# Two-layer graph convolution on one core: 42 of 49 output groups written during the second layer

**Profile.** How to read it: one execution, slowest core, us unless ns; L and a number is a source line. 1 busy time by engine, 2 the same in 40 slices (tenths; PEclk the granted TensorE clock), 3 DMA queues, 4 the chain that set the end, 5 groups by cost and what they waited for, 6 DMA issues and landing times.

```text
span 1351.4 us, 43198 instructions
## 1 busy us (share of the span) xinstructions
PE 1099.8 (81%) x11036; PEld 951.6 (70%) x11036; DVE 1172.2 (87%) x3228; ACT 989.6 (73%) x3140; POOL 844.9 (63%) x869
## 2 busy tenths in 40 slices
PE   0699999999999999985776999999999999997000
PEld 0577777777877888864665888888888888886000
DVE  6699999999999999999993888888888888888665
ACT  4888888888888887736884777777888988997000
POOL 5777777776666676506776777777777777770000
PEclk9999999999999999997997999999999999999555
DMA  4444444444444444404665333333333333330999
GB/s 95 91 98 102 96 95 96 100 96 94 90 93 91 93 96 92 85 9 178 250 249 149 79 79 81 78 77 81 77 79 79 78 79 82 76 73 25 244 255 238
DMA packets 272219, 145.23 MB, mean 107 GB/s; under 512 B 189361, under 2 KB 240689, under 8 KB 272148
## 3 DMA queue, kind: packets, MB, share of 16 engines
q1 hardware_dynamic: 244292, 118.02, 32.6%
q0 software_dynamic: 25088, 25.74, 12.3%
q10 hardware_dynamic: 2768, 0.62, 0.2%
HBM read 104.55 MB, written 38.89 MB: 106 GB/s over the span
## 4 chain that ended last, share of the span: by engine, by line
DVE 23%; issue 22%; PE 21%; POOL 12%; ACT 7%; DMA 7%; DVEq 5%; SPq 1%; ACTq 0%; POOLq 0%
PE ps_y L518 14%; POOL rows L455 11%; DMA out<-dense 6%; DVE msg L811 5%; PE ps_w L534 4%; DVE acc L860 4%; DVE masked L796 3%; DVE hot L832 3%; PE ps_t L507 2%; ACT twice L643 2%; ACT scratch L625 2%; DVE sums L958 1%; DVEq L876 1%; ACT scratch L610 1%; DVE low L822 1%
## 5 line engine op out<-in xcount | busy, mean ns | idle before, releaser
L518 PE MATMUL ps_y<-w,masked 128*128 128x256 f32 x3136 | 723.5, 384 | 24.5 <-DVE msg L811 22.2
L518 PEld LDWEIGHTS ps_y<-w,masked 128*128 128x128 f32 x3136 | 584.6, 191 | 117.5 <-DVE msg L811 42.0
L455 POOL DMA_INDIRECT rows<-in_x,idx x392 | 383.2, 977 | 174.0 <-issue 130.2
L455 POOL DMA_INDIRECT rows<-h_dram,idx x392 | 374.0, 954 | 124.1 <-issue 118.3
L860 DVE TENSOR_TENSOR acc<-ps_w,acc 128x128 f32 (+2 forms) x784 | 265.1, 338 | 37.0 <-PE ps_w L534 13.8
L811 DVE COPY_PREDICATED msg<-sel,ps_y 128x256 f32<-128x256 uint8 x588 | 258.6, 440 | 40.1 <-DVE msg L811 24.7
L796 DVE TENSOR_TENSOR masked<-ps_t,mask 128x512 f32<-128x512 f32 x392 | 268.0, 685 | 24.7 <-PE ps_t L507 22.6
L534 PE MATMUL ps_w<-msg,hot 128*128 128x64 bf16 x2176 | 214.8, 193 | 8.0 <-DVE acc L860 8.0
L643 ACT ACTIVATE twice<-rows,shift,rstd 128x128 f32<-128x128 f32 x392 | 161.5, 482 | 73.7 <-DVE shift L787 71.2
L534 PE MATMUL ps_w<-low,hot 128*128 128x64 bf16 x2176 | 214.7, 193 | 0.0
L534 PE MATMUL ps_w<-rest,hot 128*128 128x64 bf16 x2176 | 214.5, 193 | 0.0
(11 more groups left out here) (78 smaller groups left out, 1087.4 us busy)
## 6 DMA issues: line engine op xcount, KB each, us to landing
mask<-mask_dram SPq DMA_DIRECT2D x784, 64.0 KB
x_dram<-acc SPq DMA_DIRECT2D x49, 256.0 KB, 2.1
h_dram<-shown SPq DMA_DIRECT2D x49, 256.0 KB, 2.0
dense<-x_dram SPq DMA_DIRECT2D x49, 256.0 KB, 3.0
x_part<-in_x SPq DMA_DIRECT2D x97, 128.0 KB
out<-dense SPq DMA_DIRECT2D x48, 256.0 KB, 3.3
rows<-in_x,idx POOLq DMA_INDIRECT x392
rows<-h_dram,idx POOLq DMA_INDIRECT x392
```

The lines of the kernel that those rows point to most:

```text
L455: nc.gpsimd.indirect_dma_start(out=rows[:, s.u, t], out_offset=None, in_=table, in_offset=bass.IndirectOffsetOnAxis(ap=idx[:, s.u, t:t + 1 ...
L518: mm = pe.matmul(ps_y[s.u % 2][:, t].rearrange("e b o -> e (b o)"), masked[:, s.u % 2, p, t * P:t * P + P], weights(p), start=(p == 0), st ...
```

**Timings so far.**

| what | value |
|---|---|
| time, median of 3 runs | 1351.28 us (1350.82 to 1353.94) |
| profiled execution: time / span | 1353.19 us / 1351.4 us |
| PE busy | 1099.8 us (81%) |
| DVE busy | 1172.2 us (87%) |
| ACT busy | 989.6 us (73%) |
| POOL busy | 844.9 us (63%) |
| DMA, mean over the span | 107 GB/s, 145.23 MB |

**Computes.**

```python
h = relu(layernorm(x))
msg = h[src] @ W0[edge_type]                       # 16 relations
x1 = x + segment_sum(msg, dst)
h = relu(layernorm(x1))
W = einsum('rb,bio->rio', comp1, V1)
agg = segment_sum(h[src] @ W[edge_type], dst)
out = x1 + relu(agg + bias + h @ loop_weight)
```

**Patch.** The groups of the output follow the node order, and so do the sorted edges; once the second layer's steps have passed a group, nothing more is added to it. From turn 6, 20, 10 or 20 on, by the step's place in the ring of four (`SHOWS_FROM`; a turn is four steps), a step of the second layer also finishes one group: SyncE loads its x1 six steps after the step's own loads begin, VectorE does one operation (max with zero, plus x1), and SyncE stores it. 42 groups go that way. The x1 of the other seven is loaded early in the second layer into buffers that are free by then, and these seven are summed behind the layer and stored by ScalarE's DMA queue.

The bias is no longer added in the closing stage. It is split into three 16-bit parts that add up to it exactly, laid out on three partitions, and one 16-bit product per group puts it into PSUM in the middle stage, before the four products of `h @ loop_weight` that accumulate on it. VectorE prepares these parts, and a check of the data that decides whether the second layer needs one more pass, ahead of the first layer. The updates of `rel` and `off` move from the end of a layer's pass to its start, and the semaphore for gathered rows is split in two halves of two tiles.

```diff
+SHOWS_FROM = (6, 20, 10, 20)
+SHOW_CUTS = tuple(sorted({*SHOWS_FROM, *CUTS}))
...
+            def last_loads(s):
...
+                if s.fixed and first <= s.n < first + len(last_x1):
+                    n = SHOWN + s.n - first
+                    sp.dma_start(last_x1[s.n - first], x1_dram[:, n * NG * D:(n + 1) * NG * D]).then_inc(l_x1_in, 16)
+            def show_loads(w):
+                if shows(w):
+                    if not w.fixed or w.turn > SHOWS_FROM[w.u]:
+                        sp.wait_ge(f_out[w.u], place_uses(w) * 16)
+                        sp.sem_inc(held["sp"], 1)
+                    sp.dma_start(dense[:, w.u], x1_dram[:, bass.ds(shown_before(w) * (NG * D), NG * D)]
+                                 ).then_inc(f_x1_in[w.u], 16)
+            def show_stores(w):
+                if shows(w):
+                    sp.wait_ge(f_sum, shown_before(w) + (1 + w.past * SHOWN))
+                    sp.sem_inc(held["sp"], 1)
+                    tiles = dense[:, w.u].rearrange("p (t d) -> p t d", d=D)
+                    sp.dma_start(group_dram(out, shown_before(w)), tiles).then_inc(f_out[w.u], 16)
...
+                    if layer == 1:
+                        last_loads(s)
+                        show_loads(s.back(SHOW_LOAD_LAG))
...
+                    if layer == 1:
+                        show_stores(s.back(SHOW_STORE_LAG))
...
+                    pe.matmul(loops(b).rearrange("n j m -> n (j m)"), part_rows[:],
+                              bias_parts[:].rearrange("k t o -> k (t o)"), start=True, stop=False)
                     for j in range(NG // 2):
                         mm = pe.matmul(loops(b)[:, j], hT_sb[:, b.u, j * P:j * P + P],
-                                       loopw[:].rearrange("k a o -> k (a o)"), start=True, stop=True)
+                                       loopw[:].rearrange("k a o -> k (a o)"), start=False, stop=j == NG // 2 - 1)
...
+                def show(w):
+                    dve.wait_ge(L.added, w.count(each=T))
+                    dve.wait_ge(f_x1_in[w.u], (place_uses(w) + 1) * 16)
+                    tiles = dense[:, w.u]
+                    dve.scalar_tensor_tensor(tiles, acc[:, bass.ds(shown_before(w) * (NG * D), NG * D)], 0.0, tiles,
+                                             ALU.max, ALU.add).then_inc(f_sum, 1)
...
                     if lm:
                         choose(picked, 1)
+                    if layer == 1 and shows(s.back(L.add_lag)):
+                        show(s.back(L.add_lag))
...
-            def last(s):
-                if s.live:
-                    part = acc_tiles[:, bass.ds(s.n * NG, NG)]
-                    dve.tensor_tensor(part, part, bias[:].unsqueeze(1).broadcast_to([P, NG, D]),
-                                      ALU.add).then_inc(f_bias, 1)
...
+            for j, x1 in enumerate(last_x1):
+                columns = slice((SHOWN + j) * NG * D, (SHOWN + j + 1) * NG * D)
+                dve.scalar_tensor_tensor(x1, acc[:, columns], 0.0, x1, ALU.max, ALU.add).then_inc(l_sum, 1)
```

More of the change, by code:

```diff
@@ L74, in window, with shows, shown_before @@
     return next(w for first, w in reversed(WINDOWS) if n >= first)
+def shows(s):
+    return s.live and s.least >= SHOWS_FROM[s.u]
+def shown_before(s):
+    if not isinstance(s.turn, int):
+        return sum((s.turn - f if s.least >= f else 0) + (u < s.u and s.least >= f) for u, f in enumerate(SHOWS_FROM))
+    return sum(max(0, s.turn - f + (u < s.u)) for u, f in enumerate(SHOWS_FROM))
 def pipeline(eng, total, lags, step, past=0, head=1, cuts=()):
@@ L169, in two_layer_rgcn @@
         bias = sb("bias", [P, D])
+        bias_rest = sb("bias_rest", [P, D])
+        bias_parts = sb("bias_parts", [P, NG, D], BF16)
+        part_rows = sb("part_rows", [P, P], BF16)
+        reach = sb("reach", [1, ET], I32)
+        passes1 = sb("passes1", [P, 1], I32)
         idx = sb("idx", [P, RING, T], I32)
@@ L199, in two_layer_rgcn @@
         hT_sb = masked[:].rearrange("p i q e -> p (i q) e")
+        last_x1 = [shown[:, r] for r in range(RING)]
+        last_x1 += [x_part[:, 2 * r:2 * r + 2].rearrange("p i t d -> p (i t d)") for r in range(2)]
+        last_x1 += [w0[:].rearrange("k p b o -> k (p b o)")]
         ps_t = [psum(f"ps_t{i}", [P, T * P]) for i in range(2)]
@@ L206, in two_layer_rgcn @@
         const_in = sem("const_in")
+        bias_made = sem("bias_made")
         edges_in = sem("edges_in")
@@ L226, in __init__ @@
                 s.sel_in = [sem(f"sel_in{n}{i}") for i in range(RING)]
-                s.rows_in = [sem(f"rows_in{n}{i}") for i in range(RING)]
+                s.rows_in = [[sem(f"rows_in{n}{i}{h}") for h in range(2)] for i in range(RING)]
                 s.total_done = sem(f"total_done{n}")
@@ L277, in two_layer_rgcn @@
         f_x1_in = [sem(f"f_x1_in{i}") for i in range(RING)]
-        f_bias = sem("f_bias")
         f_sum = sem("f_sum")
         f_out = [sem(f"f_out{i}") for i in range(RING)]
+        l_x1_in = sem("l_x1_in")
+        l_sum = sem("l_sum")
+        l_out = sem("l_out")
+        reach_made = sem("reach_made")
         quads_by_window = [n for n, _ in WINDOWS] + [QUADS]
+        MOVES = 2 * len(WINDOWS)
         edge_tiles_by_window = [(T * n, T * quads_by_window[i + 1], w) for i, (n, w) in enumerate(WINDOWS)]
         acc_tiles = acc[:].rearrange("p (t d) -> p t d", d=D)
+        quads = [Step(n // RING, n % RING, QUADS) for n in range(QUADS)]
+        SHOWN = sum(shows(q) for q in quads)
+        shown_by_place = [sum(shows(q) for q in quads[u::RING]) for u in range(RING)]
+        assert GROUPS - SHOWN == len(last_x1)
+        lowest = [NG * shown_before(q) for q in quads]
+        REACHES = len(set(lowest))
         HT_LAG, ACC_LAG = 4, 6
+        SHOW_LOAD_LAG, SHOW_STORE_LAG = 6, 9
+        LAST_STORES = len(last_x1) + 1
         X_LAG = 4
@@ L298, in loops, with load_passes @@
             return ps_y[s.u % 2][:, 0:2].rearrange("n t b o -> n (t b o)").rearrange("n (j m) -> n j m", m=2 * D)
-        def load_passes(eng, kind):
-            return nc.values_load(passes[0:1, 0:1], engines=[kind], min_val=1, max_val=-(-NT // WINDOWS[0][1]),
+        def load_passes(eng, kind, layer):
+            count = passes1 if layer else passes
+            return nc.values_load(count[0:1, 0:1], engines=[kind], min_val=1, max_val=-(-NT // WINDOWS[0][1]) + layer,
                                   skip_runtime_bounds_check_because="a span of node tiles over WIN")
@@ L305, in high, with place_uses @@
             return words.bitcast(BF16).rearrange("... (d two) -> ... d two", two=2)[..., 1]
+        def place_uses(w):
+            return w.turn - SHOWS_FROM[w.u] + w.past * shown_by_place[w.u]
         def group_dram(table, n):
@@ L339, in x_load @@
                     sp.dma_start(x_part[0:NR, s.u, NF % T], x[NF * P:N, :]).then_inc(L.x_tail, 16)
+            def last_loads(s):
+                first = RING * SHOWS_FROM[0]
+                if s.fixed and s.n == first:
+                    for u in range(RING):
+                        sp.wait_ge(m_x1_out[u], 16 * ((GROUPS - u + RING - 1) // RING))
+                        sp.wait_ge(m_h_out[u], 16 * ((GROUPS - u + RING - 1) // RING))
+                    sp.wait_ge(m_acc, GROUPS)
+                if s.fixed and first <= s.n < first + len(last_x1):
[14 more added lines that the diff above has]
+                    sp.dma_start(group_dram(out, shown_before(w)), tiles).then_inc(f_out[w.u], 16)
             def edge_loads(L, layer, index):
-                passes_r = load_passes(sp, mybir.EngineType.SP)
+                passes_r = load_passes(sp, mybir.EngineType.SP, layer)
                 def step(s):
@@ L346, in step @@
                         if s.had(RING):
-                            sp.wait_ge(L.rows_in[s.u], s.uses(16 * T, ago=1))
-                            sp.sem_inc(held["sp"], 1)
+                            for h in range(2):
+                                sp.wait_ge(L.rows_in[s.u][h], s.uses(8 * T, ago=1))
+                                sp.sem_inc(held["sp"], 1)
                         sp.dma_start(idx[:, s.u], index[:, bass.ds(s.n * T, T)]).then_inc(L.idx_in[s.u], 16)
@@ L371, in step @@
                         sp.dma_start(sel[:, c.u], is_b[:, bass.ds(c.n * T, T)]).then_inc(L.sel_in[c.u], 16)
+                    if layer == 1:
+                        show_stores(s.back(SHOW_STORE_LAG))
                 with sp.Fori(0, passes_r) as k:
                     pass_start(sp, L, k)
-                    pipeline(sp, QUADS, L.turn_lag + 1, step, k, head=L.head)
+                    pipeline(sp, QUADS, SHOW_STORE_LAG if layer else L.turn_lag + 1, step, k, head=L.head,
+                             cuts=SHOW_CUTS if layer else ())
+                    if layer == 1:
+                        for u in range(RING):
+                            sp.wait_ge(f_out[u], (k + 1) * (16 * shown_by_place[u]))
+                            sp.sem_inc(held["sp"], 1)
```

(81 more changed lines are left out.)

**After the run.** The edit saved 6.0% of the run time.

The changed kernel takes 1271.07 us (median of 4 runs, 1268.6 to 1272.27) against 1351.78 us of the kernel before in the same comparison; the ratio is 0.9399, with a 95% interval of 0.938 to 0.9417. The profiled execution has a span of 1270.0 us, against 1351.4.

What follows compares the result with a forecast made beforehand. The prediction took DMA to bound the closing stage and TensorE the second layer. From 1351.3 us it took 93 off the end, added 10 for the second layer and 5 for preparation: 1273 us, range 1262 to 1289.

Steps and rivals of the forecast that it cites:

- The closing stage: Behind the second layer, DMA sets the 105 us; seven sums and stores stay, 12 us, taking 93 us off.
- The cost in the second layer: Second layer: of 29 us of VectorE sums, a third, 10 us, shows as TensorE delay and contention with gathers.
- the bad case: Second layer: x1's load and the sum exposed at each of 42 places, 159 us, giving 1422 us; slower: 0.03.
- The preparation: Ahead of the first layer: some 17 more small VectorE operations and six moved there, counted as 5 us.
- The bias product: Middle stage, taken to be paced by VectorE: the added bias product was counted as nothing.

**Why the prediction was right.**

Predicted were 1273 us, in a range of 1262 to 1289; the kernel took 1271.07 us. The main cause of the gain is that the closing stage, set by DMA but for 2 us at most, lost 42 of its 49 loads and stores to a layer that TensorE bounds: from the last add into `acc` to the end it took 105.0 us before and 12.4 us after, 92.6 us less. The stages ahead of it gave back 11.2 us, and -92.6 + 11.2 = -81.4 us is the difference of the two traces.

- **The closing stage: right.** The forecast was 12 us for seven sums and stores, and so 93 us off; it is 12.4 and 92.6. That DMA set the stage was shown by a run with the bias product but all transfers in place: VectorE lost its 49 adds of 33.5 us, the DMA share stayed at 0.97, the stage took 102.9 us against 105.0, and the kernel 1349.79 us against 1351.29.
- **The cost in the second layer: right in size, wrong in its cause.** 10 us were forecast as a third of VectorE's 29 us of sums showing as delay, with contention of the gathers; the layer became 8.7 us longer. The sums cost 1.7 us: with them left out the kernel took 1262.87 us, with them 1264.56 (both with SyncE's steps written out). The larger part, 6.2 us of the layer in the traces, is SyncE's issuing. In its loop over registers a pair of steps with one load and one store of the output takes it 11.0 us, where TensorE needs 10.0; it lives off its lead from step 52 to about 64, and then each of the sums up to step 80 waits for its x1 (8 waits, 6.0 us), while SyncE waits for nothing. With those steps written out, the same DMAs in the same order, the kernel took 1264.56 us against 1271.07 (ratios to the kernel before 0.9359 and 0.9399). The step that failed is the one that counted a term for VectorE and for the DMA engines, and none for the queue that issues. That queue stood in the forecast only as the bad case, with x1's load exposed at all 42 places, 159 us; it was exposed at 9 in the whole layer, 6.6 us in all and 1.2 us at most.
- **A page on that.** The Trainium skill, in "DMA: Bandwidth & Descriptors", section "Issuing engines are not separate DMA queues", says that issuing from several engines only saves the sequencer's time, "which is usually small relative to the DMA itself". For one load of 256 KB the traces agree: 0.36 us to issue it, against a median of 3.0 us until such a load had landed in the closing stage before. In sum it was the limit here, 11.0 us for two steps. The Trainium skill, in "Perfetto Trace Analysis", section "What "DMA-bound" means", names the issuing engine's sequencer as one of the things that can be the limit, seen by a track solid with DMA slices. Here SyncE was the limit, though only 6.86 of 11.0 us were slices; the gaps between them were what could be shortened. Giving the stores of the second layer to another queue was not tried.
- **The preparation: wrong in where it ends.** 5 us were counted for the added VectorE work ahead of the first layer. The layer's first masking did come 5.8 us later, but its last step only 0.45 us later; 3.9 us of the delay were made up in the first six steps. GpSimd's gathers had started only 1.7 us later than before (26.51 against 24.76 us); that they ran ahead while VectorE prepared is the likely reason, which no run shows by itself. It was not the new split wait for the rows: with that undone the kernel took 1271.72 us. How much of the delay stays is not well fixed either: in the kernel before with the bias product alone, the unchanged steps of layer one ended 3.0 us earlier than in the kernel before.
- **The bias product: right but for under 1 us that shows.** Nothing was counted. Its products took 386 ns each, and TensorE's busy time in 60 us of the middle stage rose from 44.59 to 49.77 us, while VectorE, busy 56.66 us there, stayed the fullest engine. From its first to its last group of normalized rows the stage took 99.1 us in place of 98.4.
- **Not foreseen, and not settled:** the second layer's first masking comes 2.5 us later than before, 2.1 us of that arising after the last step of the first layer. Its first gather starts at 723.30 us in place of 720.86, and the trace names no releaser for it ("issue"). In the three runs that vary the changed kernel the same difference lies between 0.7 and 1.4 us, so it is not a fixed price. With the bias product alone put into the kernel before it is 2.8 us. That run keeps the old place of the updates of `rel` and `off`, so their move is not needed for it; the bias product and its preparation are all that these runs share ahead of the second layer, and in each of them the middle stage is 0.6 to 0.7 us longer. The rest stays open.

The sum by what the traces show: 1351.4 - 92.6 + 0.45 (layer one) + 2.1 (between the layers) + 8.7 (layer two) = 1270 us, the span. That the total came out 2 us from the forecast owes something to luck: the preparation was sized 4.5 us too dear, the stretch between the layers 2.1 us too cheap, and the term for the second layer held another cause than the one that it was sized by.

**What to carry to other kernels.**

A stage that only moves data is worth its whole length if its transfers fit under a stage that another engine bounds: look at the DMA share of the stage that takes them in (0.30 to 0.37 here) and at the idle time of the engine that gets the work. Then count the queue that issues as an engine of its own: add up its issues and the gaps between them for one step, and compare with the step's length on the bounding engine; here a queue that was 10% too slow showed little until 6 us of its lead were used up. Work that is added at the start of a pipeline can be made up again, as most of the 5.8 us were here, so it need not be charged whole.

**What the runs showed of the hardware that was not expected.**

- Issuing one mask load of 64 KB does not take SyncE longer when its address comes from a register: the median is 504 ns in the loop (1058 to 1128 us) and 596 ns with the steps written out (same stretch). What differs is the time between the issues: a pair of steps had 4.14 us of gaps in the loop (11.0 - 6.86). Written out, with the same kinds of DMAs, a pair took 9.83 us in all.
- With SyncE's steps written out and the sums left out, a layer full of gathers and mask loads took another 42 loads and 42 stores of 256 KB, with its DMA share going from about 0.3 to 0.66 at the end, and was 0.7 us longer, which is less than two traces of the same layer differ by (1.2 us). In the changed kernel the densest steps, the last 18, lost nothing: the lag behind the kernel before was 12.3 us at step 80 and 11.3 us at the last one.
